# Second self attention with both tiles' queries in one PSUM bank, 28 products of ones, and the order of waits, in an eight-core decoder kernel

**Profiler page.** The page is one execution under the profiler, slowest core; times in us unless marked ns, Lnnn a source line. Parts: engine busy times, 40 slices in busy tenths (PEclk is TensorE's granted clock), DMA queues, the critical chain, the costliest instruction groups (busy, mean ns, idle before and its releaser), DMA issues.

```text
span 109.9 us, 2255 instructions; the slowest of 8 cores (107.7 to 109.9 us)
## 1 busy us (share of the span) xinstructions
PE 99.4 (90%) x814; PEld 62.4 (57%) x814; DVE 68.2 (62%) x211; ACT 64.0 (58%) x160; POOL 39.9 (36%) x81
## 2 busy tenths in 40 slices
PE   6999898989988999999999999487999979988991
PEld 2396774446642344568999996143446456445590
DVE  0675866836799996343385366969983455836511
ACT  4144446263478869973845681797789332294170
POOL 7493699997406990001915003010000006000600
DMA  3998999700000000000000000000000000000001
GB/s 85 139 184 169 363 350 336 282 32 0 6 0 3 0 0 0 6 0 0 0 0 0 0 6 0 3 0 0 6 0 0 0 0 0 6 0 0 0 0 48
DMA packets 2314, 5.56 MB, mean 51 GB/s; under 512 B 384, under 2 KB 1152, under 8 KB 2048
## 3 DMA queue, kind: packets, MB, share of 16 engines
q1 hardware_dynamic: 2160, 5.42, 17.9%
q10 hardware_dynamic: 144, 0.01, 0.1%
HBM read 5.30 MB, written 0.13 MB: 49 GB/s over the span
## 4 chain that ended last, share of the span: by engine, by line
PE 64%; DVE 16%; ACT 7%; POOL 7%; issue 4%; DVEq 0%; POOLq 0%
PE psum L1514 8%; PE psum L1192 7%; PE psum L1642 7%; PE psum L1501 7%; PE psum L1630 6%; DVE qs_s L1080 5%; ACT P L659 4%; PE psum L1463 4%; DVE negmax L994 2%; POOL rstd L463 2%; PE psum L1680 2%; PE psum L1694 2%; PE psum L1234 2%; POOL kall_x L485 1%; PE psum L1448 1%
## 5 line engine op out<-in xcount | busy, mean ns | idle before, releaser
L463 POOL TENSOR_TENSOR rstd<-veps,minus_half 128x1 f32<-128x1 f32 x10 | 5.4, 554 | 36.7 <-DVE veps L835 26.9
L735 ACT ACTIVATE P<-psum 128x512 f32<-128x512 f32 x32 | 17.4, 604 | 1.7 <-PE psum L1501 1.4
L1192 PE MATMUL psum<-busy 128*128 128x512 bf16 (+1 forms) x63 | 17.3, 378 | 1.0 <-POOL busy L491 1.0
L1086 DVE TENSOR_REDUCE qs_s<-psum 128x4 bf16<-128x1024 f32 x12 | 14.2, 1226 | 1.1 <-PE psum L1463 1.1
L1501 PE MATMUL psum<-QM_s,kz_s 128*128 128x256 bf16 (+1 forms) x64 | 10.6, 273 | 0.6 <-ACT P L735 0.6
L1463 PE MATMUL psum<-kz_s,QA_s 128*128 128x512 bf16 x32 | 10.1, 381 | 0.7 <-ACT kz_s L682 0.3
L1192 PEld LDWEIGHTS psum<-busy 128*128 128x128 bf16 x63 | 6.8, 115 | 6.0 <-issue 2.6
L776 ACT ACTIVATE hid<-psum,later 128x256 f32<-128x256 f32 x16 | 6.7, 472 | 4.4 <-PE psum L1630 4.4
L1514 PE MATMUL psum<-P,vp_s 128*32 128x256 f32 x128 | 9.1, 388 | 0.0
L1501 PEld LDWEIGHTS psum<-QM_s,kz_s 128*128 128x128 bf16 (+1 forms) x64 | 5.1, 97 | 5.9 <-ACT P L735 1.2
L1642 PE MATMUL psum<-w,hid 128*128 128x128 f32 x64 | 8.3, 276 | 0.0
(11 more groups left out here) (285 smaller groups left out, 205.0 us busy)
## 6 DMA issues: line engine op xcount, KB each, us to landing
w<-expert_w SPq DMA_DIRECT2D x2, 1024.0 KB, 12.5
fw<-mlp_w SPq DMA_DIRECT2D x2, 256.0 KB, 12.8
later<-weights_later SPq DMA_DIRECT2D x1, 487.0 KB, 12.0
mid<-weights_mid SPq DMA_DIRECT2D x1, 457.0 KB, 6.7
later_rows<-bias_rows_later SPq DMA_DIRECT2D x1, 456.0 KB, 10.1
late<-weights_late SPq DMA_DIRECT2D x1, 385.5 KB, 9.2
rows<-bias_rows SPq DMA_DIRECT2D x1, 256.0 KB, 8.3
early<-weights_early SPq DMA_DIRECT2D x1, 192.0 KB, 3.9
```

The source lines that it names most:

```text
L463: pool.tensor_tensor(rstd[:, kind, t:t + 1], veps[:, t:t + 1], minus_half[:, 0, 0:1], ALU.pow).then_inc(rstd_ready.sem, 1)
L735: act.activation(P[:, h:h + 2, kc, :], bank(at).rearrange("p (h s) -> p h s", h=2), ACT.Exp, scale=A["scale"]).then_inc(p_ready.sem, 1)
L1086: dve.tensor_reduce(qs[L][:, h:h + QH, 0], psum[:, 2 * t:2 * t + 2, :].rearrange("p b (h c) -> p (b h) c", c=S), AX.X, ALU.max, negate=Tru ...
L1192: pe.matmul(bank(to)[:, 0:128 * wide].rearrange("p (n c) -> p n c", c=128), busy[:, :], busy[:, :].unsqueeze(1).broadcast_to([128, wide, 1 ...
```

**Starting point.**

| what | us |
|---|---|
| runs | 111.91, 110.63, 111.87 |
| median of the runs | 111.87 |
| the profiled execution, its own time | 111.72 |
| its span, core 7 (first to last instruction) | 109.9 |
| spans of cores 0 to 6 | 108.1, 108.8, 107.9, 108.1, 108.9, 108.3, 107.7 |
| busy, core 7: PE, DVE, ACT, POOL | 99.4, 68.2, 64.0, 39.9 |

**Computes.**

```python
x = x + L0_attn(layernorm(x))        # "m": state-space mixer, a causal convolution and a gate
x = x + L0_xattn(layernorm(x), ctx)  # "x0": 16 heads of 8, 64 context rows
x = x + L0_ffn(layernorm(x))         # "s0": self attention with 16 heads of 4, then 8 experts
x = x + L1_attn(layernorm(x))        # "s1": self attention, below
x = x + L1_xattn(layernorm(x), ctx)  # "x1": cross attention with rotary positions, 4 key heads
x = x + L1_ffn(layernorm(x))         # "f": 128 -> 512 -> 128 with a gelu
```

```python
x_norm = x * rsqrt(mean(x * x, -1) + eps) * g
q = (x_norm @ w_q)                   # 16 heads of 8
k = (x_norm @ w_k)                   # 4 heads of 8
v = (x_norm @ w_v)                   # 4 heads of 8
q = q * rf; k = k * rf               # rf = cos + sign * sin by position
attn = softmax(q @ k.T / scale)      # each key head serves 4 query heads
s = attn @ v
return s + s @ w_o
```

**Modification.** In s1 both tiles' query and key rows go into bank 5, the first at columns 0 to 159, the second at 160 to 319, by a new table QSELF. q_filled is raised once, by the second tile's product, and VectorE waits for it ahead of the first tile only. keep_busy ahead of the key transposes is 28 in s1 as in s0. In some 25 places of all streams the order of two or three waits is turned, so that another is written first; some waits that stood ahead of a loop over the tiles now stand inside it (base_ready, gated_ready, wdrive_ready, vx_ready, kallb_ready, weights_centred, s1out_ready, q0_centred), some go to a later instruction (blanks, v_ready, x_ready on POOL), mlp_loaded goes ahead of 32 products of ones, and an early keep_busy(4) is 6. No arithmetic changes.

```diff
-        q_filled = PerLayer("q_filled", ATT, counts(T, T))
+        q_filled = PerLayer("q_filled", ATT, {"x0": T, "s0": T, "s1": 1, "x1": T})
...
+        QSELF = {"s0": ((5, 0), (1, 0)), "s1": ((5, 0), (5, 160))}
...
+            pool.wait_ge(lag_own_ready, 1)
             pool.wait_ge(second_loaded, 16)
-            pool.wait_ge(lag_own_ready, 1)
             pool.tensor_tensor(lag_wide[:, :, :], lag_own[:, 0:R].unsqueeze(1).broadcast_to([128, R, R]),
...
                 for t in range(T):
+                    dve.wait_ge(rstd_ready.sem, rstd_ready.at(L, t + 1))
                     dve.wait_ge(q_filled.sem, q_filled.at(L, t + 1))
-                    dve.wait_ge(rstd_ready.sem, rstd_ready.at(L, t + 1))
...
-                    ps = bank(QROWS[t])
-                    dve.wait_ge(q_filled.sem, q_filled.at(L, t + 1))
+                    b, at = QSELF[L][t]
+                    ps = bank(b)[:, at:at + nq + nk]
                     dve.wait_ge(rstd_ready.sem, rstd_ready.at(L, t + 1))
+                    if L == "s0" or t == 0:
+                        dve.wait_ge(q_filled.sem, q_filled.at(L, t + 1))
...
+                dve.wait_ge(k_part1.sem, k_part1.at(L, 1))
                 dve.wait_ge(qk_ready.sem, qk_ready.at(L, 2))
-                dve.wait_ge(k_part1.sem, k_part1.at(L, 1))
+                dve.wait_ge(blanks, 1)
                 mark(dve.tensor_tensor(kr, k, k1[:, :, 0, :], ALU.subtract))
...
-            keep_busy(4)
-            pe.wait_ge(wdrive_ready, 2)
+            keep_busy(6)
             for t in range(T):
                 pe.wait_ge(xnT_ready, t + 1)
+                pe.wait_ge(wdrive_ready, 2)
...
-                keep_busy(28 if L == "s0" else 20)
+                keep_busy(28)
...
-            pe.wait_ge(s1out_ready, 1)
             for t in range(T):
                 pe.wait_ge(onT_ready.sem, onT_ready.at("s1", t + 1))
+                pe.wait_ge(s1out_ready, 1)
```

More of the change, by code:

```diff
@@ L538, in _ @@
             context_keys("x0")
+            deviation("x0")
             pool.wait_ge(x_ready.sem, x_ready.at("m", T))
-            deviation("x0")
             pool.memset(negmax[:, :, :, :], 0.0).then_inc(negmax_blank, 1)
@@ L691, in attention @@
                     act.wait_ge(qk_ready.sem, qk_ready.at(L, n + 1))
+                    act.wait_ge(blanks, 1)
                     act.copy(to[:, :, 0, :], src[:, :, :]).then_inc(part.sem, 1)
@@ L706, in attention @@
                         act.activation(to, v, ACT.Identity, scale=scale).then_inc(v_ready.sem, 1)
+                act.wait_ge(qT_filled.sem, qT_filled.at(L, 1))
                 act.wait_ge(kT_filled.sem, kT_filled.at(L, 1))
-                act.wait_ge(qT_filled.sem, qT_filled.at(L, 1))
                 queries_by_row(L, 0, 1)
@@ L765, in _ @@
             cross("x0")
-            act.wait_ge(blanks, 1)
             attention("s0")
@@ L853, in add_result @@
                         dve.wait_ge(out_filled.sem, out_filled.at(L, t + 1))
+                    dve.wait_ge(base_ready.sem, base_ready.at(L, 1))
                     dve.tensor_tensor(x[:, t, :], bank(OUT[t])[:, 0:D], base[:, t, :], ALU.add).then_inc(x_ready.sem, 1)
@@ L955, in _ @@
             dve.scalar_tensor_tensor(gated[:, :], zt[:, :], 1.0, zh[:, :], ALU.add, ALU.mult).then_inc(gated_ready, 1)
+            dve.wait_ge(states_filled, 1)
             dve.wait_ge(dt_mean, 1)
-            dve.wait_ge(states_filled, 1)
             for t in range(T):
@@ L966, in _ @@
                 dve.wait_ge(y_filled, t + 1)
+                dve.wait_ge(gated_ready, 1)
                 dve.tensor_tensor(y2[:, of], bank(YB[t])[:, 0:128], gated[:, of], ALU.mult).then_inc(y_ready, 1)
@@ L1111, in _ @@
             cross("x0")
-            dve.wait_ge(blanks, 1)
             attention("s0")
@@ L1295, in cross @@
                     keep_busy(4, OUT[1])
-                    pe.wait_ge(q0_centred, 1)
                 else:
@@ L1305, in cross @@
                     pe.wait_ge(xT_ready.sem, xT_ready.at(L, t + 1))
+                    if L == "x0":
+                        pe.wait_ge(q0_centred, 1)
                     pe.matmul(bank(QROWS[t])[:, 0:n], xT[:, t * 128:t * 128 + 128], wq, start=True, stop=True).then_inc(q_filled.sem, 1)
@@ L1308, in cross @@
                     keep_busy(12, OUT[1])
-                    pe.wait_ge(vx_ready.sem, vx_ready.at("x0", 2))
                 else:
@@ L1314, in cross @@
                         pe.wait_ge(qrow_ready.sem, qrow_ready.at(L, t + 1))
+                        pe.wait_ge(vx_ready.sem, vx_ready.at(L, 2))
                         pe.transpose(bank(QT[t])[:, 0:128], qrow[:, t, :], col("ident")).then_inc(qrowT_filled.sem, 1)
@@ L1320, in cross @@
                         ins.then_inc(qrowT_filled.sem, 1)
-                if L == "x0":
-                    pe.wait_ge(weights_centred, 1)
-                pe.wait_ge(kallb_ready.sem, kallb_ready.at(L, 1))
                 for t in range(T):
                     pe.wait_ge(qTb_ready.sem, qTb_ready.at(L, t + 1))
+                    pe.wait_ge(kallb_ready.sem, kallb_ready.at(L, 1))
+                    if L == "x0":
+                        pe.wait_ge(weights_centred, 1)
                     for n in range(2):
@@ L1425, in attention @@
                 for t in range(T):
+                    b, at = QSELF[L][t]
                     pe.wait_ge(xT_ready.sem, xT_ready.at(L, t + 1))
-                    pe.matmul(bank(QROWS[t])[:, 0:n], xT[:, t * 128:t * 128 + 128], wq, start=True, stop=True).then_inc(q_filled.sem, 1)
+                    ins = pe.matmul(bank(b)[:, at:at + n], xT[:, t * 128:t * 128 + 128], wq, start=True, stop=True)
+                    if L == "s0" or t == T - 1:
+                        ins.then_inc(q_filled.sem, 1)
                 for t in range(T):
@@ L1469, in pair_with_maxima @@
                     pe.wait_ge(max_ready.sem, max_ready.at(L, T * pair + T))
+                    if pair == 0:
+                        pe.wait_ge(v_ready.sem, v_ready.at(L, 2 * T))
                     of = pair_rows(L, pair)
@@ L1533, in attention @@
                     keep_busy(4, 2)
+                copied(PAIR0)
                 pe.wait_ge(kz_ready.sem, kz_ready.at(L, 2))
-                copied(PAIR0)
                 scores_by_query(0, 0, (0,))
@@ L1547, in attention @@
                 scores_by_query(1, 1, (0,))
-                pe.wait_ge(v_ready.sem, v_ready.at(L, 2 * T))
                 pair_with_maxima(0)
```

16 lines of the change are left out of this document (7 added, 9 removed).

**After the run.** New time over old: 0.985, so faster.

The changed kernel took 109.29 us as the median of four runs (109.21 to 109.40), the kernel before 111.46 of four (110.63 to 111.91). The ratio is 0.985, with a 95% interval from 0.980 to 0.990: faster by 1.5%, less than the 2% that were called clear. Beside each other on another chip, six runs of the one and 17 of the other gave 109.44 and 110.94, ratio 0.986 (0.983 to 0.989). The prediction was 110.9, with a range from 109.0 to 111.7. Its forecast's own range, 110.1 to 111.6, misses the time, which lies at the place of its first rival, 109.0 to 109.5.

The account below looks back on a forecast made before the run. A chain of short steps hopping between engines, none the bound, with a late core setting the time. Gains 0.89 + 0.20 less 0.21 make 0.88 us: 110.84 from the profiled 111.72, 110.99 from the median, stated 110.9; range 109.0 to 111.7.

Parts of the forecast that it names:

- own range: The main forecast's time without the rivals: 110.1 to 111.6 us, given a chance of 0.61.
- first rival: No core starts late, so the six early products cost nothing either: 109.0 to 109.5 us, chance 0.24.
- The hand-over: Late waits written first, across engines: twelve places at 0.07 us and ScalarE's at 0.05 give 0.89, bounds 0.4 to 1.3.
- The stall: 0.41 us of issue ahead of s1's second kf: gain 0.36 if it goes, 0 if it stays; 0.20 taken.
- One bank: Both tiles' queries and keys of s1 in one bank: cost 0, at most 0.07 us, at the first kf.
- 28 products: Products of ones ahead of s1's key transposes: cost 0; may spare cores 1 and 4 0.6 us each, neither the slowest.
- The late core: Core 7 starts late, TensorE at about half clock in line 1234's products; stays after the change and sets the time.
- the missing late core: Named sign of a wrong forecast: no core whose products of line 1234 take twice the others', span 1 to 2 us above.
- Six early products: Two more products ahead of line 1231: cost 0 in ordinary cores, 0.21 us in the late core.
- Rivals 2 and 3: 2: number of waits counts, not order, 111.6 us, chance 0.10; 3: second tile's added waits cost, 112.4 to 113.0, chance 0.05.

**Why the prediction was right, and where not.**

*The hand-over.* Right, in mechanism and size. Twelve places at 0.07 and one at 0.05 were to give 0.89 us. The waits alone give 1.00 with the stall's move of about 0.11 in it, so 0.89. The four places between krest of s1 and the sum x behind it were put at 0.26 and gave 0.26. That the sum agrees this well is partly luck, for places in it were wrong, and they happened to cancel: lag_wide follows 0.07 earlier but gives nothing, as VectorE's scan and not lag_wide is what comes last there in an ordinary core; the mixer gave 0.21 at x that I had not counted and lost it again behind kall_x on POOL; the aggregate of line 825 and kf of s0 gave 0.07 together and not 0.14; the turned pair ahead of the first kf, which the sum left out, cost 0.07 in s1, within the stall's 0.11; the sum x at the end of x0 gave 0.07 where I had put nothing. The places of x0, of krest, of the output of s1 and of x1 came as worked out.

*The stall.* Mis-sized, and both ends of the range were drawn from the wrong question. I asked whether it goes or stays and took the middle, 0.20. It stayed, by its number, but its price differs: 0.38 in the kernel before, by the run with five idle instructions, 0.24 ahead of qf in the changed one, nothing seen in four others. That this depends on what the queue has handed over before it is argued. The changed kernel gained 0.11 at the second kf. The prediction took the end of qf from the chain, 68.31; by the timeline qf runs from 68.05 to 68.39, and of the 0.41 only 0.34 is idle time of the engine. What it drew from the section "ISA Cache" of the Trainium skill's "Advanced Engine Details and Errata", that the stall belongs to a place in the stream, is what the five idle instructions showed; the 0 that it gave by that was 0.11.

*One bank.* Cost 0 to 0.07 as said; measured 0.06 at the first kf in the kernel with it alone, and more than made up for by what it takes away, 0.35 us in all. Together with the waits it gives nothing more (95.63 against 95.59).

*28 products.* Cost 0, right. Their gain was put at 0.6 us in cores that don't set the time. This is the step that failed. It rested on one profiled execution with a late core. Such a core loses 0.8 to 0.9 us, and in most executions of the kernel before it is the slowest. Of the 1.50 us between the medians 110.94 and 109.44, 0.96 are an ordinary core's; the other 0.54 is a remainder that no run has by itself, and the end of these stretches is what the record offers for it.

*The late core.* I took it as what most runs of either kernel have, since two of three runs of the kernel before were at 111.9. Counted over 38 executions it was 12, and none of the four first runs of the changed kernel had one. So the likeliest case was the wrong one, by a sign that the prediction had named itself, the missing late core, and the first rival's time was the right one. That the time lies within the stated range is owed to that rival's low end, 109.0, and to a median without a late core. That nothing in the change prevents it was right. *Six early products.* 0 in ordinary cores, right; the 0.21 in a late one was never separated from the spread of the late starts.

*The sums.* The own range's low end, 110.1, leaves out the late core's 0.21, which the other end has; with it 1.3 + 0.36 - 0.21 = 1.45 gives 110.3.

*Rivals 2 and 3* fell, by the one turned pair and by the kernel with fewer waits.

**What to carry to other kernels.**

Where a chain hops between engines, write the wait that ends last first, so that it rides on the instruction: 0.07 us for each place on the chain, and waits that are met long before cost nothing when repeated, but for the numbers of the instructions behind them. If more than one late wait stands ahead in instructions of its own, turning these two among themselves can cost as much. Read the clock and the span of every core over many executions before naming what sets the median: a lower clock in one core of five took 0.8 to 0.9 us from the core that most often set the time, as much as some twelve such places. When a gap of fixed length stands ahead of an instruction without a releaser, count its number in the stream and move it, by an instruction more or less, to where the engine waits anyway or has work handed over.

**What the runs showed of the hardware.**

A stall of about 0.4 us stands at number 188 of VectorE's stream in ten of the fourteen kernels, in every core that was read, whatever instruction has that number: 0.41 us ahead of the second kf, 0.24 more than usual ahead of qf. A like one, 0.36 us of issue ahead of vx, stands at number 60 in the changed kernel. In the kernels with one bank alone, with fewer waits and with rstd first, where two or more operations stand right ahead of that number without a wait in an instruction of its own between them, nothing of it is seen, nor in the one with five idle instructions, where the engine waits there anyway. A packet of 8192 bytes on the instruction queue moved with the number, from 58.3 to 56.0 us behind lag_own, by five instructions that do nothing. And the idle time of TensorE ahead of the key transposes goes with its granted clock thereafter: with 1.19 us, 82 of 388 cores had a mean clock of 0.96 to 0.99, and in the four of them that were profiled it fell behind this gap; with 1.04 us and less 5 of 410 had one, and in the one that was profiled it was low at the start instead.
